# Graph attention and top-2 experts on one core: routing's products padded, the last group's experts summed in one bank, the end reordered

## The chip, the cores and the metric

The kernel runs on one core of a Trainium2 chip. The metric is device time in microseconds (us) of one execution. All data are float32.

## The reference, cut to what matters

x is 64 graphs of 128 nodes with 128 features, adj is 64 masks of 128 x 128. The program is two residual layers, each on the layer norm of x.

```python
# layer 1, for each graph b
v, q, k = relu(xn @ Wv + bv), relu(xn @ Wq + bq), relu(xn @ Wk + bk)
att = softmax((q @ k.T) * adj - NEG * (1 - adj))
x = x + relu((att @ v) @ Wo + bo)
# layer 2: routing is by graph, on the mean over its nodes
logits = mean(xl, axis=1) @ Wr + br              # 64 x 8
rw = softmax(logits)
scale = where(load > capacity, capacity / load, 1)   # load: rw summed over the graphs, times 128
top_w, top_i = top_k(softmax(rw * scale), 2); top_w = softmax(top_w)
# experts, for each graph b and its two experts e with weights w
h_e = gelu(xl @ W1[e] + b1[e])                   # 128 -> 256
out = sum_e w_e * (h_e @ W2[e] + b2[e])          # 256 -> 128
x = x + layernorm(out + xl) * gamma + beta
```

## The kernel before, in words

**Layer 1** is a software pipeline over the groups (`step` in each engine's block). It ends on TensorE with eleven filler products (`keep_busy`, line 1001: ones by ones, 256 columns, read by nobody), the transposes of the second last group's xl, and the column sums of the last group (line 1006).

**Routing** is one chain between TensorE, VectorE and ScalarE, stepwise: means by Wr (1015), transposes of the last group's xl (1017), the sum over the graphs (1019), then the top two, then `spread`: the diagonals `picked_diag` (64 rows, written on VectorE by `diagonal`, 780) are multiplied by ones, so that every partition gets each graph's expert indices (1031) and weights (1033); last the dense weights are transposed (1035) to `denseT` with 8 rows. Fillers stand at 1022 and 1032 (one each), 1037 has none (`WARM`, line 41). From the indices VectorE makes the tables `w1_at` and `w2_at` (line 794), which engines load into registers (`places`). ScalarE loads Gelu's table (567) and copies the chosen W1 of the first two graphs (575).

**Experts.** For each graph `hidden` makes four products of 128 columns (1066), ScalarE applies Gelu in four activations (587), and `experts` makes four products with W2, read from `w2_sb` at the two places of the graph (1077): two of them are added up in each half of a PSUM bank, one half for each expert. `experts` runs two graphs behind `hidden` (`LAG`), so the TensorE order is hidden of graph b, experts of graph b − 2. `first_bias2` (1038) stands behind the first hidden half: one product makes b2 weighted for all graphs, four more make the first group's into a bank. SP writes the former to DRAM and loads it back spread over the partitions, group by group (`b2bc`), with ScalarE's queue. SP's queue also copies the W1 of each graph into one of twelve buffers (`pick`, line 325), two copies a graph, from the third graph on, and stores finished groups.

**VectorE in the second half**: for each graph two weighted additions from the bank to `xl_res` (`z_of`, 833: one for each expert), statistics (841), aggregation (847), `centre` (853) and `finish` (862). GpSimd makes rstd (440, 443), adds the biases of b2 (428) and beta (432). In a loop these go by pairs of graphs; for the last four graphs they are written out (884 to 912). The last store is SP's, of graph 63 (354); graph 62 goes by ScalarE's queue (607).

Of the kernel before, what the change touches and what calls it, by code (L numbers as in the profile page):

```python
# [22 lines left out]
ALU = mybir.AluOpType  # L23
# [3 lines left out]
P = 128  # L27
G = 4
# [10 lines left out]
WARM = (9, 11, 1, 1, 0)  # L39
# [28 lines left out]
def build(nc, x, adj, Wv, bv, Wk, bk, Wq, bq, Wo, bo, Wr, br, W1, b1, W2, b2, gamma, beta, out):  # L68
# [26 lines left out]
    with ctx:  # L95
# [23 lines left out]
        b2_sb = sb("b2_sb", [E, D])  # L119
# [41 lines left out]
        picked_diag = sb("picked_diag", [GRAPHS, 2 * TOP, GRAPHS])  # L161
# [5 lines left out]
        denseT = sb("denseT", [E, GRAPHS])  # L167
# [4 lines left out]
        hT = sb("hT", [P, G, TOP * FC * P])  # L172

# [35 lines left out]
        first_picked = sem("first_picked")  # L209
        w1_moved = [sem(f"w1_moved{j}") for j in range(PICKS)]  # L210
# [46 lines left out]
        def _(sp):  # L257
# [40 lines left out]
            sp.dma_start(b2_sb[:, :], b2).then_inc(late_w_in, 16)  # L298
# [62 lines left out]
        def _(pool):  # L361
# [11 lines left out]

            def normalise(dst, g, par, ln, ready):
# [46 lines left out]
            for s in range(-2, GROUPS + 3):  # L421
                step(0, s)

# [41 lines left out]
        def _(act):  # L465
# [132 lines left out]

            for g in range(GROUPS):
                for j in range(G):  # L600
                    gelu(g, j)
                if g == 0:
                    act.wait_ge(bias2_out, 16)
                if g + 2 < GROUPS:
                    load_bias2(g + 2)
# [6 lines left out]
        def _(dve):  # L612
# [165 lines left out]
            dve.wait_ge(ident_ready, 1)  # L778

            def diagonal(lo):  # L780

                return vec.tensor_tensor(
                    picked_diag[:, lo:lo + TOP, :], repeat(ident[0:GRAPHS, 0:GRAPHS], TOP),
# [26 lines left out]
            vec.tensor_copy(denseT[:, :], b_s[0:E, 0:GRAPHS]).then_inc(route_dve, 1)  # L810
# [11 lines left out]
            def z_of(b, k):  # L822
# [8 lines left out]
                else:  # L831
# [3 lines left out]
                                         ALU.mult, ALU.add).then_inc((z0_done, z_done)[k], 1)  # L835

# [47 lines left out]
            z_of(last, 0)  # L884
            z_stats(last - 1)
            aggregate(last // 2 - 1)
            z_of(last, 1)
            centre(last - 2)
            z_of(last + 1, 0)
            centre(last - 1)  # L890
            z_stats(last)
            z_of(last + 1, 1)
            finish(last - 2)
            z_stats(last + 1)
            finish(last - 1)
            aggregate(last // 2)
            z_of(last + 2, 0)
            centre(last)
            z_of(last + 2, 1)
            centre(last + 1)  # L900
            z_stats(last + 2)
            finish(last)
            aggregate(last // 2 + 1)
            finish(last + 1)
            centre(last + 2)
            z_of(last + 3, 0)
            finish(last + 2)
            z_of(last + 3, 1)
            z_stats(last + 3)
            aggregate(last // 2 + 2)  # L910
# [5 lines left out]
        def _(pe):  # L916
# [100 lines left out]
            transposes(b_t, last_xl, xlT_in_psum)  # L1017
            pe.wait_ge(route_dve, 3)
# [5 lines left out]
            def spread(dst, lo, step):  # L1024

                pe.wait_ge(route_dve, step)
                nc.tensor.matmul(dst[:, 0:TOP * GRAPHS], ones[0:GRAPHS, 0:P],
# [5 lines left out]
            spread(b_t, 0, 18)  # L1033
            pe.wait_ge(route_dve, 21)
# [97 lines left out]
```

## Time and profile before

| | |
|---|---|
| median of 3 runs | 263.54 us (262.68 to 263.66) |
| the profiled execution | 262.93 us |
| its span, first to last instruction | 261.1 us |
| mean granted clock of TensorE | 0.968 of full speed |
| TensorE busy | 245.5 us (94%) |
| VectorE busy | 205.1 us (79%) |
| ScalarE, GpSimd busy | 175.5 us (67%), 172.8 us (66%) |

In the views, PE is TensorE's products, PEld its weight loads, DVE VectorE, ACT ScalarE, POOL GpSimd, SP SyncE; SPq and ACTq are their queues, where DMAs are issued. Times of a row count from the start of the span. The ends of products are modelled, so the pitch from one start to the next is the safer measure of them.

### The profile page before, as it was taken

Reading aid. Unit: us, or ns where it says so; the run is one execution under the profiler, and the core shown is the slowest. Engines: PE = TensorE matmul, PEld = TensorE weight load, DVE = VectorE, ACT = ScalarE, POOL = GpSimd, SP = SyncE. Lnnn points to the kernel's source line nnn. Section 1 sums busy time; section 2 is a strip of 40 time slices with the busy share of each in tenths; the row PEclk is TensorE's granted clock in tenths of the full one; section 3 lists DMA queues with packets and bytes.
Section 4 is the critical chain, followed back from the end, with each engine's and each line's share of the span. In section 5 each row is a group of like instructions: output and inputs, shape, how many; then the busy total and the mean of one; then the engine's idle time right before and its main releaser. Section 6 shows DMA issues by size and latency. Waiting matters only on the chain.

```text
span 261.1 us, 6700 instructions
## 1 busy us (share of the span) xinstructions
PE 245.5 (94%) x1774; PEld 213.7 (82%) x1774; DVE 205.1 (79%) x883; ACT 175.5 (67%) x556; POOL 172.8 (66%) x312
## 2 busy tenths in 40 slices
PE   8799999999999999979699999999999999999980
PEld 6467777777777777758469999999999999999980
DVE  3355878988888877786731699999999999999995
ACT  1368989989999999982353666666666666666640
POOL 6886499899999999648010555566655566655553
PEclk9999999999999999999856999999999999999997
DMA  6733323443332222482125676766767776877412
GB/s 199 188 107 77 111 80 98 147 126 118 123 121 82 84 80 84 158 243 76 49 82 176 207 227 210 230 224 193 216 204 235 239 233 204 237 229 222 115 36 80
DMA packets 50331, 40.15 MB, mean 154 GB/s; under 512 B 3691, under 2 KB 45766, under 8 KB 50294
## 3 DMA queue, kind: packets, MB, share of 16 engines
q1 hardware_dynamic: 48000, 35.77, 43.5%
q10 hardware_dynamic: 2198, 3.75, 5.3%
q8 instruction: 16, 0.26, 0.5%
q0 software_dynamic: 96, 0.20, 0.2%
q14 instruction: 21, 0.17, 0.2%
HBM read 14.90 MB, written 4.23 MB: 73 GB/s over the span
## 4 chain that ended last, share of the span: by engine, by line
PE 77%; DVE 7%; POOL 6%; issue 3%; ACT 3%; DMA 1%; POOLq 0%; SPq 0%; DVEq 0%; ACTq 0%
PE bank_q L1066 6%; PE bank_k L1066 6%; PE bank_p L1066 6%; PE bank_v L1077 6%; PE bank_w L1077 5%; PE bank_y L1066 5%; PE bank_t L1077 5%; PE bank_s L1077 5%; PE bank_q L984 4%; PE bank_v L984 4%; PE bank_k L984 4%; PE bank_w L942 4%; PE bank_s L942 4%; PE bank_y L942 4%; PE bank_p L934 4%
## 5 line engine op out<-in xcount | busy, mean ns | idle before, releaser
L862 DVE SCALAR_TENSOR_TENSOR x_res<-xl_res,rstd,x_res 128x128 f32<-128x128 f32 x64 | 35.8, 594 | 1.0 <-POOL rstd L443 0.8
L440 POOL TENSOR_SCALAR z_var<-mv 128x2 f32<-128x2 f32 (+1 forms) x33 | 6.5, 196 | 43.0 <-DVE mv L847 43.0
L395 POOL TENSOR_TENSOR rstd<-ln_var,neg_half 128x8 f32<-128x8 f32 (+1 forms) x21 | 28.3, 1349 | 0.0
L378 POOL TENSOR_SCALAR xn<-x_res,neg_mean,rstd 128x128 f32<-128x128 f32 x64 | 27.7, 448 | 0.5
L432 POOL TENSOR_TENSOR x_res<-x_res,beta_bc 128x512 f32<-128x512 f32 x16 | 21.6, 1350 | 9.3 <-DVE w_bc L807 9.3
L378 POOL TENSOR_SCALAR xl<-x_res,neg_mean,rstd 128x128 f32<-128x128 f32 x60 | 26.0, 447 | 1.6
L587 ACT ACTIVATE hT<-bank_k,w_pick 128x128 f32<-128x128 f32 x64 | 18.3, 368 | 13.2 <-PE bank_k L1066 13.2
L428 POOL TENSOR_TENSOR xl_res<-xl_res,b2bc 128x512 f32<-128x512 f32 x15 | 20.3, 1357 | 9.1 <-DMA b2bc<-bias_scratch 9.1
L587 ACT ACTIVATE hT<-bank_q,w_pick 128x128 f32<-128x128 f32 x64 | 18.2, 368 | 11.9 <-PE bank_q L1066 11.9
L587 ACT ACTIVATE hT<-bank_y,w_pick 128x128 f32<-128x128 f32 x64 | 18.3, 368 | 10.7 <-PE bank_y L1066 10.7
L587 ACT ACTIVATE hT<-bank_p,w_pick 128x128 f32<-128x128 f32 x64 | 18.3, 368 | 10.2 <-PE bank_p L1066 10.2
L443 POOL TENSOR_TENSOR rstd<-z_var,neg_half 128x2 f32<-128x2 f32 (+1 forms) x33 | 23.0, 697 | 2.7
L484 ACT ACTIVATE prob<-score,neg_max 128x128 f32<-128x128 f32 x64 | 24.8, 390 | 0.0
L853 DVE SCALAR_TENSOR_TENSOR xl_res<-xl_res,mv,gamma_bc 128x128 f32<-128x128 f32 x64 | 22.8, 356 | 0.0
L494 ACT ACTIVATE bank_y<-bank_y,rden 128x128 f32<-128x128 f32 x64 | 17.9, 354 | 1.5 <-PE bank_y L942 1.5
L1066 PE MATMUL bank_q<-xlT_res,w_pick 128*128 128x128 f32 x128 | 17.9, 285 | 0.4 <-ACT w_pick L575 0.4
L942 PE MATMUL bank_y<-vw,probT 128*128 128x128 f32 x128 | 17.1, 276 | 1.1 <-DVE x_res L668 1.1
L841 DVE BATCH_NORM_STATS2 stats<-xl_res 128x6 f32<-128x128 f32 x64 | 18.1, 282 | 0.0
L1066 PE MATMUL bank_k<-xlT_res,w_pick 128*128 128x128 f32 x128 | 17.9, 285 | 0.0
L1066 PE MATMUL bank_p<-xlT_res,w_pick 128*128 128x128 f32 x128 | 17.8, 284 | 0.0
L942 PEld LDWEIGHTS bank_y<-vw,probT 128*128 128x128 f32 x128 | 15.7, 192 | 2.5 <-ACT probT L518 1.4
L942 PE MATMUL bank_w<-wo_sb,vT 128*128 128x128 f32 x128 | 17.1, 277 | 0.3 <-ACT vT L475 0.3
(131 smaller groups left out, 677.6 us busy)
## 6 DMA issues: line engine op xcount, KB each, us to landing
w_pick<-w_sb SPq DMA_DIRECT2D x124, 129.0 KB, 2.7
x_res<-in_x SPq DMA_DIRECT2D x16, 256.0 KB, 3.6
adj_sb<-in_adj SPq DMA_DIRECT2D x16, 256.0 KB, 3.2
xl_res<-xl SPq DMA_DIRECT2D x16, 256.0 KB, 2.3
out<-x_res SPq DMA_DIRECT2D x15, 256.0 KB, 3.1
b2bc<-bias_scratch ACTq DMA_DIRECT2D x14, 256.0 KB, 3.6
w_sb<-in_L_ffn_W SPq DMA_DIRECT2D x1, 1024.0 KB, 5.7
b2bc<-bias_scratch SPq DMA_DIRECT2D x1, 256.0 KB, 3.5
```

The lines of the kernel that those rows point to most:

```text
L378: op = nc.gpsimd.tensor_scalar(dst[:, j * D:(j + 1) * D], graph(x_res, g * G + j), neg_mean[:, par, at:at + 1], rstd[:, par, at:at + 1], A ...
L395: nc.gpsimd.tensor_tensor(rstd[:, par, lo:hi], ln_var[:, par, lo:hi], neg_half[:, lo:hi], ALU.pow).then_inc(ln_ready, 1)
L432: nc.gpsimd.tensor_tensor(by_graph(group(x_res, g)), by_graph(group(x_res, g)), repeat(beta_bc[:, :], G), ALU.add).then_inc(shifted, 1)
L443: nc.gpsimd.tensor_tensor(rstd[:, par, cut], z_var[:, par, cut], neg_half[:, cut], ALU.pow).then_inc(z_rstd_ready, 1)
L484: last = nc.scalar.activation(prob[:, j * P:(j + 1) * P], score[:, j * P:(j + 1) * P], ACT.Exp, scale=-1.0, bias=neg_max[:, par, j:j + 1], ...
L587: last = nc.scalar.activation(hT[:, j, at:at + P], h_banks[j][:, at:at + P], ACT.Gelu, bias=w1_pick[:, b % PICKS, k, FF + f:FF + f + 1])
L853: vec.scalar_tensor_tensor(graph(xl_res, b), graph(xl_res, b), mv[:, b // G % 2, b % G, 0:1], gamma_bc[:, :], ALU.subtract, ALU.mult).then ...
L862: vec.scalar_tensor_tensor(graph(x_res, b), graph(xl_res, b), rstd[:, b // G % 2, b % G:b % G + 1], graph(x_res, b), ALU.mult, ALU.add).th ...
L942: op = nc.tensor.matmul(dst[:, cut], left[:, cut], right[:, cut] if right.shape[-1] == GD else right, start=True, stop=True)
L984: nc.tensor.matmul(dst[:, :], w[:, :], xnT[:, :], start=True, stop=True).then_inc(done, 1)
L1066: op = nc.tensor.matmul(h_banks[j][:, at:at + P], w1_pick[:, b % PICKS, k, f * P:(f + 1) * P], graph(xlT_res, b), start=True, stop=True)
L1077: op = nc.tensor.matmul(y_banks[j][:, k * D:(k + 1) * D], hT[:, j, (k * FC + f) * P:(k * FC + f + 1) * P], w2_sb[:, bass.ds(at[k] + f * D, ...
```

## The change

- **Fillers and rows in routing.** `WARM` becomes (9, 11, 4, 3, 1, 1): one filler after the transposes of the last xl, four in place of one behind the sum over the graphs, three in place of one behind the first spread, one each before and behind the small transpose. `picked_diag`, `denseT` and `b2_sb` get 128 rows; the rows that hold nothing are zeroed on GpSimd, and the products take all 128. SP waits for the zeroing before it loads b2, VectorE before it writes the first diagonal.
- **The last group's experts.** While ScalarE works on group 14, it also writes the W2 of the last four graphs, multiplied by their weights, to `w2_own` (eight activations of 256 columns). TensorE adds all four products of such a graph up in one place of its bank (`last_experts`), and VectorE adds that in one step (`z_of_last`).
- **Order.** TensorE does experts of graph 60 before the hidden halves of 62 and 63. VectorE's written-out end has a new order.

```diff
-WARM = (9, 11, 1, 1, 0)
+WARM = (9, 11, 4, 3, 1, 1)
...
-        b2_sb = sb("b2_sb", [E, D])
+        b2_sb = sb("b2_sb", [P, D])
-        picked_diag = sb("picked_diag", [GRAPHS, 2 * TOP, GRAPHS])
+        picked_diag = sb("picked_diag", [P, 2 * TOP, GRAPHS])
-        denseT = sb("denseT", [E, GRAPHS])
+        denseT = sb("denseT", [P, GRAPHS])
+        w2_own = sb("w2_own", [P, G, TOP, FC * D])
...
@@ block.sync
-            sp.dma_start(b2_sb[:, :], b2).then_inc(late_w_in, 16)
+            sp.wait_ge(rows_cleared, 1)
+            sp.dma_start(b2_sb[0:E, :], b2).then_inc(late_w_in, 16)
@@ block.gpsimd, behind the loads of Wq, Wk, Wv
+            nc.gpsimd.memset(b2_sb[:, :], 0.0).then_inc(rows_cleared, 1)
@@ block.gpsimd, behind layer 1's last step
+            nc.gpsimd.memset(picked_diag[:, :, :], 0.0).then_inc(rows_cleared, 1)
+            nc.gpsimd.memset(denseT[:, :], 0.0).then_inc(rows_cleared, 1)
@@ block.scalar
+            def own_w2(j, at):
+
+                b = GRAPHS - G + j
+                for k in range(TOP):
+                    nc.scalar.activation(w2_own[:, j, k, :],
+                                         w2_sb[:, bass.ds(at[j * TOP + k], FC * D)], ACT.Identity,
+                                         scale=w_bc[:, k, b:b + 1]).then_inc(w2_own_ready, 1)
             for g in range(GROUPS):
+                if g == GROUPS - 2:
+                    act.wait_ge(experts_ready, 3)
+                    act.wait_ge(w2_in, 16)
+                    at = places(mybir.EngineType.Activation, w2_at, GRAPHS - G, G, FC * D)
                 for j in range(G):
                     gelu(g, j)
+                    if g == GROUPS - 2:
+                        own_w2(j, at)
@@ block.vector, routing
+            dve.wait_ge(rows_cleared, 3)
...
@@ block.vector, the end
+            def z_of_last(b):
+
+                dve.wait_ge(e_in_psum, b + 1)
+                if b % G == 0:
+                    dve.wait_ge(res_ready, b // G)
+                vec.tensor_tensor(graph(xl_res, b), graph(xl_res, b), y_banks[b % G][:, 0:D],
+                                  ALU.add).then_inc(z_done, 1)
...
             last = GRAPHS - 4
-            z_of(last, 0)
             z_stats(last - 1)
             aggregate(last // 2 - 1)
-            z_of(last, 1)
+            z_of_last(last)
             centre(last - 2)
-            z_of(last + 1, 0)
             centre(last - 1)
             z_stats(last)
-            z_of(last + 1, 1)
             finish(last - 2)
+            finish(last - 1)
+            z_of_last(last + 1)
             z_stats(last + 1)
-            finish(last - 1)
             aggregate(last // 2)
-            z_of(last + 2, 0)
+            z_of_last(last + 2)
+            z_stats(last + 2)
+            aggregate(last // 2 + 1)
             centre(last)
-            z_of(last + 2, 1)
+            z_of_last(last + 3)
+            z_stats(last + 3)
+            aggregate(last // 2 + 2)
             centre(last + 1)
-            z_stats(last + 2)
             finish(last)
-            aggregate(last // 2 + 1)
             finish(last + 1)
             centre(last + 2)
-            z_of(last + 3, 0)
             finish(last + 2)
-            z_of(last + 3, 1)
-            z_stats(last + 3)
-            aggregate(last // 2 + 2)
             centre(last + 3)
             finish(last + 3)
@@ block.tensor, routing
             transposes(b_t, last_xl, xlT_in_psum)
+            keep_busy(b_v, WARM[5])
...
-                nc.tensor.matmul(dst[:, 0:TOP * GRAPHS], ones[0:GRAPHS, 0:P],
+                nc.tensor.matmul(dst[:, 0:TOP * GRAPHS], ones[:, 0:P],
...
             spread(b_t, 0, 18)
+            keep_busy(b_v, WARM[4])
...
-                                          denseT[:, j:j + 1].broadcast_to([E, P]), b2_sb[:, :],
+                                          denseT[:, j:j + 1].broadcast_to([P, P]), b2_sb[:, :],
...
@@ block.tensor, the end
+            def last_experts(j):
+
+                b = GRAPHS - G + j
+                pe.wait_ge(gelu_done, b + 1)
+                pe.wait_ge(w2_own_ready, TOP * (j + 1))
+                pe.wait_ge(z_done, b - G + 1)
+                for n in range(TOP * FC):
+                    op = nc.tensor.matmul(y_banks[j][:, 0:D], hT[:, j, n * P:(n + 1) * P],
+                                          w2_own[:, j, n // FC, n % FC * D:(n % FC + 1) * D],
+                                          start=(n == 0), stop=(n == TOP * FC - 1))
+                op.then_inc(e_in_psum, 1)
...
-            for g in range(2, GROUPS):
+            for g in range(2, GROUPS - 1):
                 group_step(g, True)
-            at = places(mybir.EngineType.PE, w2_at, GRAPHS - LAG, LAG, FC * D)
-            for n in range(LAG):
-                experts(GRAPHS - LAG + n, G - LAG + n, at[n * TOP:(n + 1) * TOP])
+            last = GROUPS - 1
+            at = places(mybir.EngineType.PE, w2_at, last * G - LAG, LAG, FC * D)
+            for j in range(LAG):
+                hidden(last, j)
+                experts(last * G + j - LAG, (j - LAG) % G, at[j * TOP:(j + 1) * TOP])
+            last_experts(0)
+            hidden(last, 2)
+            hidden(last, 3)
+            for j in range(1, G):
+                last_experts(j)
```

## Rows read from the trace of the kernel before

**Rows 1.** The page: TensorE's granted clock in 40 slices, in tenths of full speed.
```profile
PEclk9999999999999999999856999999999999999997
```

**Rows 2.** The chain that ended last: start us, us, what; start of the experts.
```profile
133.29 2.05 PE bank_q L1066 x8
...
135.96 2.00 PE bank_s L1045 x8
...
142.90 0.89 PE bank_y L1066 x8
```

**Rows 3.** Windows: stretch, length, busy us (count) PE, PEld, DVE, ACT, POOL; PEclk, DMA share, GB/s.
```profile
126.00:128.00 2.00, 1.28 (x11) 0.92 (x10) 0.94 (x7) 0.87 (x3) 0.00 (x0) 1.00 0.34 131
128.00:130.00 2.00, 0.84 (x3) 0.44 (x4) 1.59 (x11) 0.58 (x3) 0.00 (x0) 0.65 0.00 0
130.00:142.00 12.00, 11.40 (x44) 9.31 (x45) 3.28 (x14) 5.49 (x16) 1.26 (x1) 0.50 0.31 103
```

**Rows 4.** The end: timeline of VectorE and GpSimd, and of the chain one TensorE row (250.99).
```profile
250.43 0.34 DVE L833 SCALAR_TENSOR_TENSOR xl_res<-bank_v,w_bc,xl_res 128x128 f32<-128x128 f32 x1
250.99 0.91 PE bank_w L1077 x8
...
256.46 0.35 DVE L862 SCALAR_TENSOR_TENSOR x_res<-xl_res,rstd,x_res 128x128 f32<-128x128 f32 x1 [0.24 <-issue]
256.73 0.35 DVE L833 SCALAR_TENSOR_TENSOR xl_res<-bank_t,w_bc,xl_res 128x128 f32<-128x128 f32 x1
257.11 0.29 DVE L841 BATCH_NORM_STATS2 stats<-xl_res 128x6 f32<-128x128 f32 x1
257.44 0.18 DVE L847 BATCH_NORM_AGGREGATE mv<-stats 128x2 f32<-128x6 f32 x1
...
258.14 0.55 POOL L443 TENSOR_TENSOR rstd<-z_var,neg_half 128x1 f32<-128x1 f32 x1
258.78 0.35 DVE L862 SCALAR_TENSOR_TENSOR x_res<-xl_res,rstd,x_res 128x128 f32<-128x128 f32 x1 [0.78 <-POOL rstd L443]
```

**Rows 5.** Timeline of routing: start us, us, engine, line, operation, out<-in, count [idle before <-releaser].
```profile
119.31 4.91 PE L920 MATMUL bank_v<-ones 128*128 128x256 f32 x22
...
126.60 0.66 PE L934 MATMUL bank_t<-ident,xl 128*128 128x128 f32 x4
...
127.72 0.28 PE L1019 MATMUL bank_s<-rt,r 64*64 64x8 f32 x2 [0.47 <-DVE r L765]
...
129.78 0.79 PE L1027 MATMUL bank_w<-picked_diag,ones 64*128 64x128 f32 x2 [1.16 <-DVE picked_diag L782]
...
130.48 1.28 ACT L567 ACT_TABLE_LOAD   x1
...
130.61 0.48 DVE L794 TENSOR_SCALAR w_at<-bank_w 1x128 int32<-1x128 f32 x2 [0.48 <-PE bank_w L1027]
...
131.56 0.28 DVE L782 TENSOR_TENSOR picked_diag<-ident,picked 64x128 f32<-64x128 f32 x1
...
131.77 1.34 ACT L575 ACTIVATE w_pick<-w_sb 128x258 f32 x4
...
132.39 0.16 DVE L805 TENSOR_TENSOR rt<-rt 64x8 f32<-64x8 f32 x1
```

**Rows 6.** Timeline: a clearing on GpSimd at the start, VectorE's last normalisation of layer 1.
```profile
0.87 0.32 POOL L363 MEMSET ones<- 128x258 f32 x1
...
123.90 1.12 DVE L732 TENSOR_SCALAR xl<-x_res,neg_mean,rstd 128x128 f32<-128x128 f32 x4 [1.81 <-POOL rstd L395]
```

**Rows 7.** SP's queue: timeline of its DMAs, and the W1 copies of graph 8 alone.
```profile
136.30 0.49 SPq L339 DMA_DIRECT2D bias_scratch<-bias  x1
137.49 2.42 SPq L325 DMA_DIRECT2D w_pick<-w_sb  x4
...
L325 SPq DMA_DIRECT2D w_pick<-w_sb x2: 486/502/518, 143.9 to 144.5; - x2
...
DMA to landing us min/median/max: 3.2/3.6/4.1
```

**Rows 8.** Timeline: ScalarE's activations of one graph in the last group.
```profile
247.46 1.14 ACT L587 ACTIVATE hT<-bank_k,w_pick 128x128 f32<-128x128 f32 x4 [0.65 <-PE bank_k L1066]
```

More of the change, by code:

```diff
@@ L209, in build @@
         first_picked = sem("first_picked")
+        w2_own_ready = sem("w2_own_ready")
+        rows_cleared = sem("rows_cleared")
         w1_moved = [sem(f"w1_moved{j}") for j in range(PICKS)]
@@ L778, in _ @@
             dve.wait_ge(ident_ready, 1)
+            dve.wait_ge(rows_cleared, 3)
             def diagonal(lo):
                 return vec.tensor_tensor(
-                    picked_diag[:, lo:lo + TOP, :], repeat(ident[0:GRAPHS, 0:GRAPHS], TOP),
+                    picked_diag[0:GRAPHS, lo:lo + TOP, :], repeat(ident[0:GRAPHS, 0:GRAPHS], TOP),
                     picked[:, lo:lo + TOP].unsqueeze(2).broadcast_to([GRAPHS, TOP, GRAPHS]),
@@ L809, in _ @@
             dve.wait_ge(route_pe, 5)
-            vec.tensor_copy(denseT[:, :], b_s[0:E, 0:GRAPHS]).then_inc(route_dve, 1)
+            vec.tensor_copy(denseT[0:E, :], b_s[0:E, 0:GRAPHS]).then_inc(route_dve, 1)
             dve.wait_ge(route_pe, 6)
```

## The prediction

> **What bounds the kernel now.** I read the page first: of the engines in the table above TensorE is by far the busiest, and its granted clock is at full speed (2.4 GHz) in all but a few of the forty slices [rows 1]. So a part that TensorE waits for, or runs slowly in, is worth its whole length; a part beside it is worth nothing. Then the chain of waits, in order of time. In the second half it is TensorE alone: one half-step (four products of 128 columns, two instructions each) takes 0.89 us, so one graph, a hidden half and an expert half, takes 1.79. But at the start of that half the same half-steps take 2.05 and 2.00 us [rows 2]. The windows say why: the granted clock is 1.00 until 128, then falls, and is 0.50 (1.2 GHz) from 130 to 142, where the short steps begin. Before it fell TensorE had worked 1.28 us of two, much of it on small products, and then 0.84 of two [rows 3]. This is the routing, where TensorE waits for VectorE and ScalarE in turns. Last I read the timeline at the end: the chain's last whole half-step of TensorE starts at 250.99, two more follow, so it is done at 253.68; VectorE's last result is out at 258.78 + 0.35 = 259.13, 5.45 us later [rows 4]. So there are two places to win: the slow clock, and the tail.
>
> **The clock.** From the first hidden half at 133.29 to the half-step at 142.90 the chain holds 9.61 us of TensorE work [rows 2]: four half-steps (q, k, p, v; 32 instructions) and the ten of the first bias. At 0.89 us per eight, 42 instructions take 4.67 us. A clock that stays up gives **4.9 us**.
>
> Does it stay up? The change adds fillers: one after the transposes at 126.60, four in place of one after 127.72, three in place of one after the first spreading product, and one each around the small transpose. A filler costs 4.74/11 = 0.43 us at full clock, from the eleven in a row [rows 5] (4.91 less the modelled end of the last). Do they fit their gaps? The transposes end near 127.03, one filler later it is 127.46, and the next product is at 127.72: free. Four from 127.94 take 1.72 and end at 129.66; the spread waits for VectorE's diagonal until 129.78 [rows 5]: free by 0.1. The padding to 128 rows costs no time: the bias products of 8 rows take the same 2.00 us as hidden ones of 128 [rows 2]. At full clock the spread is over 0.45 us sooner than now (its two instructions need about 0.3 us instead of 0.8), so VectorE's index tables start at 130.16 instead of 130.61 [rows 5]. Three fillers then end at 131.3, before the second diagonal (131.56 + 0.28 − 0.45 = 131.4). VectorE's last routing step moves from 132.39 to 131.94, and with it the small transpose and the table load of TensorE's queue that stands before the first hidden half: 132.85 instead of 133.29, **0.45 us**. ScalarE doesn't undo this: its picks for the first graph are two of four copies that start at 131.77 after the table load and go at 0.32 us, so they are there at 132.5 [rows 5].
>
> A gap is thus filled, not removed, and between 124.1 (end of the eleven fillers) and 127.0 nothing is added. The trace shows the clock at 1.00 past the transposes at 126.60, up to 128, and its fall only after them [rows 3, 5]. The Trainium skill, "TensorE: Matmul & The Clock Gate", Part 4, says that transposes don't count as TensorE work for the clock in the way that products do; by it this stretch would be as bare as a wait, the fall could come before the four fillers, and the sum would be that of the first rival.
>
> **The zeroing.** b2_sb is cleared on GpSimd right after its weight DMAs; ones, twice its size, took 0.32 us there [rows 6], and GpSimd then waits for x's statistics: nothing. SP's new wait for it is passed long before SP comes to b2: nothing. picked_diag and denseT are cleared after GpSimd's last step, when it has nothing to do until the experts; at some 0.4 us in all they run beside VectorE's last normalisation at 123.90, which is on the chain [rows 6]. Ends: nothing, or the 0.3 us for which a GpSimd instruction of that size could hold VectorE. I take nothing, since VectorE's new wait comes 5 us later.
>
> **What is late next.** With TensorE 5.3 us earlier, graphs come sooner than their W1 copies. SP copies the first two (graphs 2 and 3), waits for bias2, writes it, reads its table and goes on with graph 4. bias2 is ready when the second bias product is: now SP's write is at 136.30 [rows 7]; it comes earlier by 0.45 for the start, by 2.05 − 0.89 = 1.16 for the first hidden half and by some 0.25 for the bias product behind it, 1.86 in all, while TensorE comes 5.35 earlier in the end. So the lead of the copies shrinks by 3.5 us. The tightest is graph 8: its copies are issued at 143.9 and 144.5 and land 3.2 and 4.1 us later, at 148.6 [rows 7]; its hidden half stands ten half-steps behind graph 3's of 142.90 [rows 2], at 151.8. The lead of 3.2 becomes −0.3. Graph 6 keeps some 0.5, if the two bias2 loads that now lie closer together don't slow it. Ends: no stall, or 1.2 us (a landing of the slow kind for graphs 6 and 8 both). I take **0.3 us** lost. Later SP makes good its lead: four copies took 2.42 us [rows 7], so eight and a table load take under 6 of the 7.15 us of a group.
>
> **Pre-weighted W2.** ScalarE does eight copies of 256 columns in group 14, two per graph. The nearest row is 258 columns, 1.34 us for four [rows 5], pitch 0.32: 0.64 per graph. ScalarE has 0.65 idle before each graph's activation [rows 8], and the activations' own pitch leaves 0.1 more; the one table load in front (under 0.7 us, SP's gap from 136.79 to 137.49 with the same in it [rows 7]) delays the first activation by no more than that. TensorE reads an activation result 1.4 us or more after it is there (two graphs' lag less the activation's 1.14), also for graph 60 in its new place. So nothing, on TensorE. Its own work stays the same: four products accumulate in one bank instead of two and two; the order changes, the sum doesn't.
>
> **The tail.** VectorE loses four of eight weighted additions and gets a new order. Its pitch is 0.27 (256.46 to 256.73); a step that needs the one before costs more: 0.38 from the addition to its statistics, 0.33 on to the aggregation [rows 4]. Walked through from 250.43, where VectorE leaves its loop [rows 4]: statistics 59, aggregation, addition 60, two centrings, statistics 60, two finishes reach 252.6; graph 61's addition, statistics and aggregation 253.5; 62's and a centring 254.6; 63's addition, statistics, aggregation 255.4; then centre, finish, finish, centre, finish, centre, finish: 257.46. The aggregation of graph 63 starts at 255.28, so GpSimd's 0.26 + 0.28 + 0.64 (z_var, the step to rstd, and rstd as from 258.14 to 258.78 [rows 4]) is done at 256.46, hidden under those seven steps; today it is bare for 0.78 us. Gain 259.13 − 257.46 = **1.7 us**. Ends: 1.0 (the four additions at 0.25 alone), and 3.2, if the chain alone counted: 253.68 + 0.38 + 0.33 + 0.26 + 0.28 + 0.64 + 0.35 = 255.92. I take the walk. The stores after the last finish (2.0 us to the span's end) stay.
>
> **Sum.** 261.10 − 0.45 − 4.9 + 0.3 − 1.7 = 254.35 us of span. The profiled execution took 262.93, 1.83 more than its span: 256.2. It was 0.6 under the median of the three runs; without the slow stretch runs should lie closer together, so I stay near the profiled one: **256.3 us**.
>
> **Rivals.** (1) The clock falls all the same, just before the four fillers, and comes back among them. Then four fillers take 3.45 us instead of 1.72 and the first spread is 1.7 us late: 257.9. If the next three run slow too, the second spread comes at 134.5 instead of 131.4: 3.1 us, 259.3. For it: the thin stretch before 127 is untouched. Against: the clock of now was still up at 128 [rows 3]. By the Trainium skill's sentence on transposes (same title, Part 4) it would be this one. Chance 0.25.
> (2) The copies of W1 become the bound for graphs 6 to 9 beyond what I took: up to 0.9 more, 257.2. Chance 0.10.
> (3) Slower: the fillers run at the slow clock and it doesn't come back before the experts. Place: routing's fillers, queued ahead of the spreads on TensorE. Price: the experts start 3.1 us later than now and lose the same 4.9: 262.93 + 3.1 − 1.7 = 264.3. It decides when the slow stretch goes on for over 7 us after the experts' start (1.4 us of later start against 4.9 − 3.5), as it does now, from 133.29 to 142. Against: today's stretch before recovery held waits and 8-row products; the fillers and padding are there instead. Chance 0.04.
> (4) The tail gains nothing, as the copies on ScalarE need a second function table: a load is 1.28 us [rows 5], two per graph, 10.2 us in group 14 less 1.4 of slack: 265. Plain copies ran after the Gelu load with no new one [rows 5]; chance 0.02.
>
> **Numbers.** The forecast itself has 0.59. The range goes from 254.6 (tail at 3.2) to 259.2 (all but the worst of rival 1). A measurement of this kernel tells 0.5%, 1.3 us, from no change: faster by more 0.94, within 0.02, slower 0.04.
>
> **What would show it.** Right: granted clock 1.00 from 124 to the last matmul; 0.89 us for the first hidden half; it starts near 132.9; VectorE's bare wait for rstd at the end gone, and 3.8 us from the last matmul to the last finish. Wrong: a stretch at 0.50 with fillers of 0.86 us, TensorE waiting for w_pick at graphs 6 to 9, table loads on ScalarE in group 14, or VectorE's steps in the tail at more than 0.3 us each.

## The result and the profile after

The changed kernel took 258.66 us in the median of four runs (257.76 to 260.11), beside 263.11 us (262.50 to 263.66) for the kernel before in the same session: ratio 0.983, 95% interval 0.9807 to 0.9855. Run again unchanged beside other kernels, it took 257.97 us (257.19 to 259.84) against 263.06, ratio 0.980 (0.9767 to 0.984). So it is faster by some 4.5 to 5 us. The forecast of 256.3 had the direction and the range (254.6 to 259.2) right; its point was 2.4 us short of the first median and 1.7 short of the second, and the profiled execution (260.11) lies outside the range.

The profiled execution is the slowest of its four, 260.11 us with a span of 258.3. The page's clock line, in 40 slices as in [rows 1], shows a dent of one slice in place of three (the 7 in the last slice there lies behind TensorE's last product):

```profile
PEclk9999999999999999999989999999999999999999
```

The windows (columns as in [rows 3]) place it. The clock is up to 128, low until 131.5, and up from then on, where the kernel before had it at 0.50 from 130 to 142:

```profile
126.00:128.00 2.00, 1.71 (x13) 1.21 (x12) 1.02 (x7) 0.81 (x3) 0.00 (x0) 1.00 0.34 131
128.00:130.00 2.00, 2.00 (x7) 1.62 (x8) 1.55 (x11) 0.52 (x4) 0.00 (x0) 0.52 0.00 0
130.00:132.00 2.00, 2.00 (x8) 1.71 (x7) 0.28 (x2) 1.70 (x3) 0.00 (x0) 0.62 0.00 0
132.00:134.00 2.00, 1.98 (x10) 1.30 (x9) 1.80 (x10) 1.06 (x4) 0.00 (x0) 1.00 0.00 0
```

The timeline of the same place, for TensorE and one row of VectorE (132.02), answers to [rows 5] and [rows 2]:

```profile
128.10 3.66 PE L949 MATMUL bank_v<-ones 128*128 128x256 f32 x8
131.60 0.39 PE L1057 MATMUL bank_w<-picked_diag,ones 128*128 128x128 f32 x2
...
132.02 0.48 DVE L819 TENSOR_SCALAR w_at<-bank_w 1x128 int32<-1x128 f32 x2 [1.71 <-PE bank_w L1057]
...
134.84 1.05 PE L1098 MATMUL bank_q<-xlT_res,w_pick 128*128 128x128 f32 x8
...
139.86 1.06 PE L1098 MATMUL bank_y<-xlT_res,w_pick 128*128 128x128 f32 x8
140.76 1.06 PE L1109 MATMUL bank_w<-w_sb,hT 128*128 x8
142.24 1.16 PE L1098 MATMUL bank_q<-xlT_res,w_pick 128*128 128x128 f32 x8 [0.42 <-DMA w_pick<-w_sb]
143.23 1.06 PE L1109 MATMUL bank_s<-w_sb,hT 128*128 x8
145.19 1.16 PE L1098 MATMUL bank_k<-xlT_res,w_pick 128*128 128x128 f32 x8 [0.91 <-DMA w_pick<-w_sb]
```

Three things are to be seen. The four fillers (eight instructions) ran at the slow clock and took some 3.5 us, so the first spread started at 131.60 instead of 129.78, VectorE sat idle for 1.71 us for it, and the experts began at 134.84 instead of 133.29. From there to the fourth hidden half (graph 3) it is 139.86 − 134.84 = 5.02 us instead of 9.45. And two hidden halves, of graphs 4 and 5, waited for their copies of W1: a pitch of 1.48 and 1.96 us where 0.89 is due.

The 9.45 is 142.74 − 133.29 by the timeline of the kernel before, which has this row for graph 3's hidden half:

```profile
142.74 1.06 PE L1066 MATMUL bank_y<-xlT_res,w_pick 128*128 128x128 f32 x8
```

The chain's row for it, 142.90 in [rows 2], begins only where the half-step before it ends, so the prediction's 9.61 is 0.16 too long. Here and below starts are taken from timelines alone.

SP's queue, to be read beside [rows 7], shows where those copies stood, its view of line 330 how long they took to land, and the last row who waited:

```profile
133.99 1.89 SPq L330 DMA_DIRECT2D w_pick<-w_sb  x3
136.61 0.49 SPq L344 DMA_DIRECT2D bias_scratch<-bias  x1
137.80 3.72 SPq L330 DMA_DIRECT2D w_pick<-w_sb  x4
141.56 0.60 SPq L351 DMA_DIRECT2D b2bc<-bias_scratch  x1
...
L330 SPq DMA_DIRECT2D w_pick<-w_sb x3: 518/521/1815, 138.4 to 141.0; - x3
...
  PE bank_k L1098: 0.9, 1
...
DMA to landing us min/median/max: 3.5/3.8/4.2
```

They are the first behind SP's wait for bias2 (written at 136.61); one of them took 1.8 us to issue, and the three of this view landed 3.5 to 4.2 us after their issue, where those of 134 took 2.0 to 2.1.

Last the end, to be read beside [rows 4] (TensorE's last half-step, VectorE, GpSimd's last rstd):

```profile
251.60 1.06 PE L1122 MATMUL bank_t<-w_own,hT 128*128 128x128 f32 x8
...
253.43 0.28 DVE L867 TENSOR_TENSOR xl_res<-xl_res,bank_t 128x128 f32<-128x128 f32 x1
...
254.07 0.18 DVE L880 BATCH_NORM_AGGREGATE mv<-stats 128x2 f32<-128x6 f32 x1
...
254.89 0.56 POOL L453 TENSOR_TENSOR rstd<-z_var,neg_half 128x1 f32<-128x1 f32 x1
...
255.97 0.35 DVE L895 SCALAR_TENSOR_TENSOR x_res<-xl_res,rstd,x_res 128x128 f32<-128x128 f32 x1
```

At the pitch of 0.89 TensorE is done at 252.49 and VectorE at 256.32: 3.83 us of tail, and no wait for rstd in front of the last finish. Before, by the same measure, the tail was 5.62 us: TensorE's last half-step there is this row of its timeline, 0.17 us earlier than the prediction had counted on from the chain's 250.99:

```profile
252.62 1.06 PE L1077 MATMUL bank_t<-w_sb,hT 128*128 x8
```

The spans then balance, in us: start of the experts +1.55; the first half-steps 5.02 − 9.45 = −4.43; waits for copies +1.86 (from graph 3's hidden half to the last half-step it is 251.60 − 139.86 = 111.74, before 252.62 − 142.74 = 109.88); tail −1.79. Sum −2.81, measured 258.3 − 261.1 = −2.8. The profile of the unchanged repeat, f1, has no fall of the clock before TensorE is done: its experts begin at 133.29, waits cost 249.38 − 138.31 − 109.88 = 1.19, and its span is 256.1. Only 0.5 of the 1.19 lies at graphs 5 and 6 (142 to 145). The other 0.7 lies at three hidden halves far behind bias2, at 194.31, 216.02 and 226.95 (graphs 34, 46 and 52), each behind copies that took 3.8 to 4.3 us to land. Timelines of f1, TensorE and two of SP's stores, nine groups apart:

```profile
138.31 1.06 PE L1098 MATMUL bank_y<-xlT_res,w_pick 128*128 128x128 f32 x8
...
144.08 1.16 PE L1098 MATMUL bank_p<-xlT_res,w_pick 128*128 128x128 f32 x8
...
194.31 1.16 PE L1098 MATMUL bank_p<-xlT_res,w_pick 128*128 128x128 f32 x8
...
216.02 1.16 PE L1098 MATMUL bank_p<-xlT_res,w_pick 128*128 128x128 f32 x8
...
249.38 1.06 PE L1122 MATMUL bank_t<-w_own,hT 128*128 128x128 f32 x8
...
167.91 0.59 SPq L337 DMA_DIRECT2D out<-x_res  x1
...
236.10 0.59 SPq L337 DMA_DIRECT2D out<-x_res  x1
```

SP took (236.10 − 167.91) / 9 = 7.58 us a group there, more than TensorE's 7.15, so the lead of the copies shrank again (7.10 in the first profile, 7.23 in f2's, where no later half-step is late).

### The profile page after: what moved, and what is told of

The parts are those of the page before. It is cut to its first block, busy times and chain, and to the rows that moved or that the text cites. A ratio compares the mean times of both kernels' runs of the same rounds, so it can differ in the third digit from the quotient of the medians.

```text
span 258.3 us, 6733 instructions
## 1 busy us (share of the span) xinstructions
PE 245.0 (95%) x1790; PEld 213.1 (83%) x1790; DVE 204.5 (79%) x879; ACT 178.3 (69%) x564; POOL 173.6 (67%) x315
## 4 chain that ended last, share of the span: by engine, by line
PE 75%; DVE 8%; POOL 6%; issue 3%; DMA 3%; ACT 2%; SPq 2%; POOLq 0%; DVEq 0%; ACTq 0%
PE bank_k L1098 5%; PE bank_t L1109 5%; PE bank_q L1098 5%; PE bank_s L1109 5%; PE bank_y L1098 5%; PE bank_v L1109 5%; PE bank_w L1109 5%; PE bank_p L1098 5%; PE bank_q L1013 4%; PE bank_v L1013 4%; PE bank_k L1013 4%; PE bank_w L971 4%; PE bank_s L971 4%; PE bank_y L971 4%; PE bank_p L963 4%
## 5 line engine op out<-in xcount | busy, mean ns | idle before, releaser
L895 DVE SCALAR_TENSOR_TENSOR x_res<-xl_res,rstd,x_res 128x128 f32<-128x128 f32 x64 | 36.9, 614 | 0.3 <-issue 0.3
L886 DVE SCALAR_TENSOR_TENSOR xl_res<-xl_res,mv,gamma_bc 128x128 f32<-128x128 f32 x64 | 21.8, 342 | 0.0
L1098 PE MATMUL bank_k<-xlT_res,w_pick 128*128 128x128 f32 x128 | 17.0, 276 | 0.9 <-DMA w_pick<-w_sb 0.9
L1098 PE MATMUL bank_q<-xlT_res,w_pick 128*128 128x128 f32 x128 | 17.0, 276 | 0.4 <-DMA w_pick<-w_sb 0.4
L1013 PE MATMUL bank_q<-xnT,wq_sb 128*128 128x512 f32 x32 | 16.5, 597 | 0.7 <-ACT xnT L521 0.7
```

The lines of the kernel that those rows point to most:

```text
L886: vec.scalar_tensor_tensor(graph(xl_res, b), graph(xl_res, b), mv[:, b // G % 2, b % G, 0:1], gamma_bc[:, :], ALU.subtract, ALU.mult).then ...
L895: vec.scalar_tensor_tensor(graph(x_res, b), graph(xl_res, b), rstd[:, b // G % 2, b % G:b % G + 1], graph(x_res, b), ALU.mult, ALU.add).th ...
L1013: nc.tensor.matmul(dst[:, :], w[:, :], xnT[:, :], start=True, stop=True).then_inc(done, 1)
L1098: op = nc.tensor.matmul(h_banks[j][:, at:at + P], w1_pick[:, b % PICKS, k, f * P:(f + 1) * P], graph(xlT_res, b), start=True, stop=True)
```

## The experiments

The theory to be tested: what the forecast missed is TensorE waiting for W1 copies, because SP's wait for bias2 stands in front of them, plus a clock that still falls in some executions. The rivals: the waits cost nothing in the end, as the tail is bound by VectorE; the clock alone makes the difference; the padding does nothing, or does it all; the order of the end gives the gain, not the saved additions. All kernels compute the whole output. Medians, and ratios to the kernel before, measured beside them:

| kernel | us | ratio (95%) |
|---|---|---|
| f1 as changed | 257.97 | 0.980 (0.9767 to 0.984) |
| e1 bias2 by ScalarE | 257.84 | 0.979 (0.9759 to 0.9829) |
| e2 without the new fillers | 260.23 | 0.988 (0.9846 to 0.9916) |
| e3 without the padding | 260.12 | 0.987 (0.9829 to 0.9911) |
| e4 with the old end | 260.39 | 0.987 (0.9836 to 0.991) |
| f2 = e1 and one more filler | 256.73 | 0.976 (0.9728 to 0.9793) |
| f3 = e1 without the new fillers | 259.31 | 0.984 (0.9817 to 0.9871) |
| f4 new order, two additions a graph | 260.45 | 0.989 (0.9864 to 0.9919) |
| g1 = f2 again | 257.12 | 0.978 (0.9751 to 0.9812) |
| g2 = f2 without the padding | 257.80 | 0.979 (0.9765 to 0.9812) |
| g3 = f2 with the old end | 258.62 | 0.982 (0.9795 to 0.984) |
| g4 copies ahead of bias2 on SP | 259.15 | 0.984 (0.9815 to 0.9863) |

e1 to e4 were measured beside one another, and so were f1 to f4 and g1 to g4.

**e1: bias2 goes by ScalarE's queue.** SP's wait, its write and its one load are gone from SP; ScalarE issues them after its first and second graph's activations.

```diff
-            sp.wait_ge(bias2_ready, 1)
-            sp.dma_start(bias2_dram, bias2[:, :]).then_inc(bias2_out, 16)
...
+                    if g == j == 0:
+                        act.wait_ge(bias2_ready, 1)
+                        act.dma_start(bias2_dram, bias2[:, :]).then_inc(bias2_out, 16)
+                    if g == 0 and j == 1:
+                        act.wait_ge(bias2_out, 16)
+                        load_bias2(1)
```

> The changed kernel, but bias2 is written to DRAM by ScalarE's queue behind graph 0's activations, and its first load stands there behind graph 1's; SP goes on with the W1 copies of graph 4 without a wait. Theory A (the shortfall against the forecast is TensorE's wait for the W1 copies of graphs 4 and 5, 2.0 us in the profile of the changed kernel): the two waits go, about 256.7 us, and 255.2 in runs in which the clock does not fall. Theory B (the shortfall is the clock, which still falls for one stretch of 3.4 us in routing and makes the experts start 1.7 us late): nothing changes, 258.7 us.

In e1's profile no half-step is late for W1 by more than 0.1 us. The window 128 to 130 shows a full clock under the same fillers, the timeline puts graph 4's hidden half at 140.13, and the view of SP's copies has the slow landings still there, even longer:

```profile
128.00:130.00 2.00, 2.00 (x11) 1.56 (x11) 1.55 (x11) 0.52 (x4) 0.00 (x0) 1.00 0.00 0
...
140.13 1.06 PE L1096 MATMUL bank_q<-xlT_res,w_pick 128*128 128x128 f32 x8
141.92 1.06 PE L1096 MATMUL bank_k<-xlT_res,w_pick 128*128 128x128 f32 x8
...
L330 SPq DMA_DIRECT2D w_pick<-w_sb x4: 518/518/533, 138.0 to 139.9; - x4
...
DMA to landing us min/median/max: 2.8/4.5/5.1
```

So the landing is not what the edit mends; the copies are issued one behind the other from 133.11 on, and the lead covers it. From graph 3's hidden half to the last half-step it takes 110.07 us (f1: 111.07), and its span is 255.1 (f1: 256.1). The medians alone, 257.84 and 257.97, don't tell the two kernels apart, and e1's lies between the two that were expected (256.7 and 258.7).

**e2: the new fillers out, the padding stays.**

```diff
-WARM = (9, 11, 4, 3, 1, 1)
+WARM = (9, 11, 1, 1, 0, 0)
```

> The changed kernel with the fillers of before (one and one, none around the small transpose); padding, pre-weighted W2 and the new end stay. If the fillers hold the clock: it falls as in the kernel before, the first half-steps of the experts take 2.0 us again, no wait for the W1 copies, and only the tail's 1.65 us is left of the gain: 261.4 us. If the padding to 128 rows does it alone: about 258.7 us or less, with the clock up in the experts.

The clock falls at 126.86 and stays down for 10.2 us, over the first expert half-steps. Windows of e2:

```profile
126.00:128.00 2.00, 1.68 (x10) 1.18 (x10) 1.02 (x7) 0.55 (x3) 0.00 (x0) 0.71 0.34 131
128.00:130.00 2.00, 1.40 (x4) 0.66 (x4) 1.49 (x10) 0.82 (x4) 0.00 (x0) 0.50 0.00 0
...
136.00:138.00 2.00, 2.00 (x14) 1.82 (x13) 0.49 (x2) 0.81 (x4) 0.00 (x0) 0.73 0.07 16
138.00:140.00 2.00, 2.00 (x20) 2.00 (x20) 0.49 (x1) 1.31 (x6) 0.00 (x0) 1.00 0.39 130
```

That is shorter than before (128.6 to 142.3, 13.7 us), and it holds over runs: the mean clock of e2's six is 0.975 to 0.979, f3's six have 0.974 to 0.986, and no run of the kernel before is above 0.970. So the padding alone is worth something. e2 is 3.2 us under the kernel before, of which the tail has 1.8. Neither of the expected times (261.4; 258.7 or less) came out: the padding does a part, and e2 loses 1.1 us to late copies (110.99 us from graph 3's hidden half to the last half-step), which were expected not to wait.

**e3: the padding out, the fillers stay.** picked_diag, denseT and b2_sb have 64, 8 and 8 rows again, nothing is cleared, and the products take those rows.

```diff
-                nc.tensor.matmul(dst[:, 0:TOP * GRAPHS], ones[:, 0:P],
+                nc.tensor.matmul(dst[:, 0:TOP * GRAPHS], ones[0:GRAPHS, 0:P],
...
-                                          denseT[:, j:j + 1].broadcast_to([P, P]), b2_sb[:, :],
+                                          denseT[:, j:j + 1].broadcast_to([E, P]), b2_sb[:, :],
```

> The changed kernel with the products of 64 and 8 rows of before, and no zeroing; fillers and end stay. If rows that hold nothing do not matter for the clock: 258.7 us, as the changed kernel. If they do: the clock falls in more of the executions or for longer, 259 to 261 us, with the bias products of 8 rows at the slow clock.

260.12 us; the clock fell at 127.17 for 3.4 us and was back before the experts, as in the changed kernel's profile. 8-row bias products behind it did not hold it down. The median is 1.5 and 2.2 us above the changed kernel's two, neither of them measured beside it, and the intervals of the ratios overlap: not settled here, so it was asked again in g2.

**e4: the end of the kernel before** (`z_of` twice a graph, the old order, no w2_own).

> The changed kernel with the end of the kernel before (two weighted additions a graph, no weighting on ScalarE, experts of the last group in the old order); routing as changed. If the end is worth what the two profiles show (5.45 less 3.83 us from the last product to the last result): 1.6 us slower than the changed kernel, 260.3 us. If pre-weighting on ScalarE costs TensorE something in group 14: less than that, down to 0.

Tail in the profile 5.6 us instead of 3.8, as before; 260.39 us, 1.7 and 2.4 above the changed kernel's two medians, which were not measured beside it. So nothing shows that the gain of the end is lost elsewhere; g3 asks it again.

**f1: the changed kernel again**, beside f2 to f4.

> The changed kernel once more, unaltered, as the measure for the three others of this call on the same chip: 258.7 us, with TensorE waiting 1 to 2 us for W1 copies among graphs 4 to 8, and the clock falling in some executions for 3.4 us.

257.97 us, with no fall of the clock in its profile; the waits for W1 are smaller than in the first profile (1.19 us in all) but there, and more than half of them stand where the theory doesn't put them.

**f2: e1 and one more filler**, behind the last of layer 1's steps, so that TensorE works while VectorE's last normalisation is out.

```diff
             step(0, GROUPS + 2)
+            keep_busy(b_v, 1)
```

> The first experiment (bias2 by ScalarE's queue) with one more filler between the last transposes of layer 1 and the column sums, where TensorE waits for VectorE. If the stretch that holds only transposes is what lets the clock fall in some executions: it falls in fewer of them, a median nearer to the best 257.1 of the first experiment, 257.3 us. If not: 257.8 us, as the first experiment. If the filler delays the column sums: up to 0.4 more.

256.73 us, five of six runs within 256.4 to 256.9, all below f1's fastest (257.19); the sixth took 258.4 at a mean clock of 0.987. Its timeline has nothing but work from the first hidden half to the last product:

```profile
133.09 1.05 PE L1097 MATMUL bank_q<-xlT_res,w_pick 128*128 128x128 f32 x8
...
138.11 1.06 PE L1097 MATMUL bank_y<-xlT_res,w_pick 128*128 128x128 f32 x8
...
247.99 1.06 PE L1121 MATMUL bank_t<-w_own,hT 128*128 128x128 f32 x8
```

From 138.11 to 247.99 it is 109.88 us, as in the kernel before, where f1 took 111.07 and the first profile of the change 111.74. f2 differs from f1 in two things, the queue and the filler; what each gives of the 1.2 us is not shown.

**f3: e1 without the new fillers.**

> The first experiment (bias2 by ScalarE's queue) with the fillers of before. Theory A (the clock's gain is given back to the W1 copies): where the copies do not bind, the fillers are worth more than in the changed kernel (there 1.6 us, 260.2 less 258.7): the slow clock costs its 3 us here, 260.5 us. Theory B (copies do not matter): the fillers are worth the same 1.6 us: 259.4 us.

259.31 us; the clock falls at 128.69 for 10.2 us, no product waits for W1. That is theory B's time (259.4), not A's (260.5). Against e1, not measured beside it, the fillers are worth 1.5 us, no more than in the changed kernel (260.23 − 258.66 = 1.6); against f2, which has one filler more, 259.31 − 256.73 = 2.6. So f3 doesn't show that the copies took back the fillers' gain; e2 has late copies (1.1 us) without the fillers too.

**f4: the new order with two weighted additions a graph.**

```diff
-            z_of_last(last + 3)
+            z_of(last + 3, 0)
+            z_of(last + 3, 1)
```

> The changed kernel with the new order of the end, on TensorE and VectorE, but two weighted additions a graph and no weighting on ScalarE. If the four additions saved are the larger part of the end's gain: 1.0 us slower than the changed kernel, 259.7 us, and 4.8 us from the last product to the last result. If the order alone brings it: 258.9 us, 4.0 us.

Timeline of f4's end, for TensorE, VectorE and GpSimd:

```profile
249.09 1.06 PE L1089 MATMUL bank_t<-w_sb,hT 128*128 x8
...
251.90 0.73 DVE L842 SCALAR_TENSOR_TENSOR xl_res<-bank_t,w_bc,xl_res 128x128 f32<-128x128 f32 x2
...
253.55 0.55 POOL L451 TENSOR_TENSOR rstd<-z_var,neg_half 128x1 f32<-128x1 f32 x1
...
254.89 0.35 DVE L871 SCALAR_TENSOR_TENSOR x_res<-xl_res,rstd,x_res 128x128 f32<-128x128 f32 x1
```

The tail is 255.24 − 249.98 = 5.26 us, more than the 4.8 that was expected. So of the 1.8 us gained at the end the order alone gives 5.62 − 5.26 = 0.36, the four saved additions the other 1.4: a `z_of` pair takes 0.73 here, the one sum 0.28 in the changed kernel. rstd was no longer in front of the last finish in f4 either; with VectorE busy without a gap, hiding it wins little. The median is 2.5 us above f1's, beside which it was measured, and the tail explains 1.4 of that; the spans of the two profiles, neither with a fall, differ by 1.1 (257.2, 256.1). The rest stays open.

**g1: f2 again.**

> The fastest so far (bias2 by ScalarE's queue, one more filler before the column sums), unaltered, as the measure for the two that follow: 256.7 us.

257.12 us; three of six runs at 256.7 to 256.8, one at 257.4, and two above 258.3 with a lower mean clock (0.990 and 0.989, the others 0.994 to 0.998). The extra filler doesn't rule the fall out, and that it makes it rarer is not shown: by time and mean clock it is one run of six in f2 and two of six here, and in e1 (258.8 at 0.990, 258.6 at 0.988) two of six as well.

**g2: f2 without the padding.**

> The fastest so far with the products of 64 and 8 rows of before and without the zeroing. If the rows that hold nothing do not matter where the fillers stand: 256.7 us, and as few falls of the clock. If they do: the clock falls in most executions, 1.5 us each time, 258.2 us.

257.80 us, interval overlapping g1's. With the fillers in, the padding's effect is not shown. Both unpadded profiles have a fall of 3.4 us, and in both the tail is 4.2 us instead of 3.8: VectorE stands still for 0.63 us instead of 0.26 before the finishes of graphs 58 and 59, and the profile names nothing that it waited for. The reason stays open.

**g3: f2 with the old end.**

> The fastest so far with the end of the kernel before. From the profiles so far (5.61 us from the last product's start to the last result with the old end, 3.80 with the new one): 1.8 us more, 258.5 us.

258.62 us, 1.5 above g1, beside which it was measured: the end's gain on a kernel almost without copy waits (0.2 us in g1's profile, 0.3 in g3's).

**g4: SP copies graphs 4 and 5 before it waits for bias2**; its load of the biases stands behind graph 7's copies.

```diff
-            sp.wait_ge(bias2_ready, 1)
-            sp.dma_start(bias2_dram, bias2[:, :]).then_inc(bias2_out, 16)
             for b in range(G, GRAPHS):
...
                 if b == G + 1:
+                    sp.wait_ge(bias2_ready, 1)
+                    sp.dma_start(bias2_dram, bias2[:, :]).then_inc(bias2_out, 16)
+                if b == G + 3:
```

> The changed kernel with SP's queue in another order only: the W1 copies of graphs 4 and 5 before its wait for bias2, and the load of bias2's second group behind the copies of graph 7. Theory A (TensorE waits because the copies start behind bias2): the wait goes without ScalarE's queue too, 257.3 us against 258.0 to 258.7. Rival: the wait only moves to bias2, which now lands later for graph 4's additions, and nothing is gained: 258 us or more.

259.15 us, the rival's time. In the profile the clock is up and the waits for W1 are down to 0.5 us (110.41; f1: 1.19), and its span is still 256.2 us, as f1's (256.1). GpSimd and VectorE at the start of the experts, and the end, in g4's timeline:

```profile
146.27 1.27 POOL L439 TENSOR_TENSOR xl_res<-xl_res,b2bc 128x512 f32<-128x512 f32 x1 [12.32 <-DMA b2bc<-bias_scratch]
...
148.70 1.56 DVE L896 SCALAR_TENSOR_TENSOR x_res<-xl_res,rstd,x_res 128x128 f32<-128x128 f32 x2 [3.84 <-issue]
...
248.64 1.06 PE L1123 MATMUL bank_t<-w_own,hT 128*128 128x128 f32 x8
...
253.90 0.35 DVE L896 SCALAR_TENSOR_TENSOR x_res<-xl_res,rstd,x_res 128x128 f32<-128x128 f32 x1
```

GpSimd sat for 12.3 us in front of the late biases (8.7 in f1); the rstd of the first graphs is queued behind that on GpSimd, and VectorE lost 3.8 us. It can hardly make that good: between 160 and 231.4 it is busy 70.63 of 71.40 us. So a hundred microseconds later the tail is 254.25 − 249.53 = 4.7 us instead of 3.8; f2 has VectorE busy for 67.11 of the same 71.40. The wait had only changed its place, from TensorE to VectorE: 0.7 us less in copies, 0.9 more in the tail. The median is 2.0 above g1's, but that is not the price of the place alone: four of the six runs have a mean clock of 0.986 to 0.989, as g2's and g3's profiled runs, in which it fell, and g1 differs by a filler too.

What the twelve together say of the first theory goes by one measure, from graph 3's hidden half to the last half-step, 109.88 us in the kernel before. With bias2 on SP the profiles have 111.74 (first), 111.91 (e4), 111.07 (f1), 111.01 (f4), 110.99 (e2), 110.41 (g4) and 110.22 (e3); with it on ScalarE's queue 109.88 (f2, g2), 109.89 (f3), 110.07 (e1, g1) and 110.19 (g3). That is shown in the traces, one execution of each. That it is worth about 1 us of time rests on these profiles and on f2 against f1, which differ by a filler too, not on e1's median; and why f1 lost 0.7 us far behind bias2 the theory doesn't say.

## Why the prediction was right or wrong

Change of each step against the kernel before, in us: as predicted, in f1's profile, whose clock did not fall, and in the first profile of the change.

| step | predicted | f1 | first profile |
|---|---|---|---|
| experts start | −0.45 | 0.00 | +1.55 |
| first half-steps | −4.9 | −4.43 | −4.43 |
| waits for W1 copies | +0.3 | +1.19 | +1.86 |
| tail | −1.7 | −1.80 | −1.79 |
| sum, from a span of 261.1 | 254.35 | 256.06 | 258.29 |

The last row is the measured spans, 256.1 and 258.3. So in f1 the forecast's miss is the copies (0.9), the clock and the start (0.5 each), in the first profile the start (2.0) and the copies (1.6); the tail was right.

**Clock, 4.9 us: right in kind, 4.4 in size.** The stretch of before was 9.45, not 9.61, and the 42 instructions take 5.02, not 4.67: the first hidden half and the bias products behind it take 135.43 − 133.09 = 2.34 us in f2, where 18 instructions at 0.111 are 2.0. The fillers' own sum held: at full clock, in f1, the first spread starts at 129.95, 2.06 us after the sum over the graphs, as before (129.78 − 127.72).

**Does it stay up? Both answers came true.** Rival 1 (chance 0.25) is what the first profile shows, down to its numbers: four fillers at the slow clock (3.45 forecast, some 3.5 measured), the first spread 1.65 us later than in f1 (1.7 forecast), the next three at full speed again. f1's profile of the same kernel has no fall. Over runs of one kernel the time doesn't follow the mean clock alone: of the first four runs the one at 0.999 took 258.63 and the one at 0.994 took 257.76, so the clock is not the whole spread; and the mean takes in the time behind TensorE's last product too, so that f1's profiled execution has 0.994 without a fall and the first one 0.992 with it. The prediction drew on the Trainium skill's "TensorE: Matmul & The Clock Gate", Part 4 (transposes don't count like products); the runs neither bear that out nor exclude it, since the fall at 128.09 came after the transposes in one execution, and the same transposes passed without one in f1.

**Start 0.45 earlier: not seen.** In f1 the experts start at 133.29, as before. There all of routing is 0.17 us later (its sum over the graphs at 127.89; in f4 it is at 127.66, and the experts start at 133.06), so 0.17 of the 0.45 is gained. The spread at full clock gave 0.30 where 0.45 was counted: the second one comes at 131.76, 0.31 earlier by that measure, but the small transpose behind the new filler at 132.61, as before: of the 0.31 some 0.14 is lost there. A filler that is free for the engine can still stand in front of a product that somebody waits for.

**W1 copies, 0.3 us (bounds 0 and 1.2): the term that was mis-sized most**, with 1.2 measured in f1 and 1.9 in the first profile. The mechanism was argued right (bias2 comes earlier by less than TensorE does, so the lead shrinks, rival 2; SP's write of bias2 came 1.24 earlier in f1, at 135.06, where 1.86 was counted), the place and size were not; so rival 2 (chance 0.10) came true beside rival 1, at other graphs than it named. I looked at graph 8, whose copies landed late before. Bound were graphs 4 and 5 in the first profile, the first two behind the wait for bias2, and 5 and 6 in f1: one issue of 1.8 us (1.65 in f1) and landings of 3.5 to 4.2 came just there. The upper bound should have been that slow landing at the copies with the least lead. The sentence "Later SP makes good its lead" failed too: it counts eight copies and a table load, under 6 us a group, and leaves out SP's store of each group (0.6) and issues of 1.4 to 2.1 us (in six of nine groups); with them f1's SP takes 7.58 us a group, more than TensorE's 7.15, and 0.7 us is lost there.

**Pre-weighted W2, nothing: right.** ScalarE's timeline in group 14 has the two copies of a graph in what was idle time [rows 8], with no table load among them, and no product waits:

```profile
237.51 1.14 ACT L597 ACTIVATE hT<-bank_q,w_pick 128x128 f32<-128x128 f32 x4 [0.64 <-PE bank_q L1098]
238.53 0.92 ACT L613 ACTIVATE w_own<-w_sb,w_bc 128x256 f32 x2
239.32 1.16 ACT L597 ACTIVATE hT<-bank_k,w_pick 128x128 f32<-128x128 f32 x4
```

So rival 4 (another function table) is out. **Zeroing, nothing: right**; VectorE's last normalisation takes the same 1.12 us as in [rows 6]. **Tail, 1.7 us: right** (1.8), by the walk; the bounds 1.0 and 3.2 were not needed. g3 has it as 1.5 in the medians. **Rival 3** (the experts themselves at the slow clock) needs the fillers to fail; without them, in e2 and f3, the slow stretch did reach 10.2 us.

**What gave the gain**, by parts: without fillers the padding shortens the slow stretch from 13.7 to 10.2 us (e2, f3), about 1.4 us of time (e2: 3.2 less 1.8 for the tail); the new fillers 1.6 to 2.3 (e2 against the changed kernel's two medians, not measured beside it), or 2.6 (f3 against f2, which has one more); the end 1.5 to 1.8; 1.2 to 1.9 us went into waits for W1 copies. With bias2 on ScalarE's queue and one more filler the kernel takes 256.73 and 257.12 us, below the medians of both kernels of this case.

## What to carry to other kernels

When a slow stretch of one engine is mended, the whole feed of that engine has to be re-dated: for each queue take the transfers just behind a wait, and give them the slowest landing that the trace shows anywhere, not the usual one. Before a wait in a queue is moved out of the way, follow what is behind it on the engine that gets it: here one place cost nothing that the profiles show (ScalarE's queue), and the other lost 0.9 us at the end for 0.7 saved in copies, because a delay of VectorE lasted to the end for want of slack. Count all that a queue does in one round, stores and slow issues too, against the round of the engine that it feeds. Put fillers into gaps only as far as the next product that somebody waits for, and count on the clock to fall in some executions all the same.

## What the runs showed of the hardware that was not expected

- The same program, with the same fillers, had a clock fall at 128.09 in one profiled execution and none in another (f1). No row shows what decides it.
- Around the start of the experts, some copies of 129 KB land 3.5 to 5.1 us after their issue instead of 2.0, in all four profiles looked at for this (changed, f1, e1, f2), and in three of them (not e1) one issue on SP takes 1.65 to 1.8 us instead of 0.52. It happens later as well: over all copies of the first profile the landing takes 2.0, 2.6 and 5.5 us (shortest, median, longest), and the longest issue 1.97. In the changed kernel the DMA view of 138.4 to 139.0 has one load of instructions there, which held one of the sixteen DMA engines for 17% of 16 × 0.6 us, 1.6 us:

```profile
q8 instruction: 1, 0.02, 17.0%
```

The Trainium skill, "DMA: Bandwidth & Descriptors", "Why a DMA increments its semaphore by 16 and not by 1", says that the data are there only when all sixteen parts have reported. That would make one occupied engine enough to hold a copy back, and the trace agrees as far as it goes; that the load is the cause was not tried, and in e1 the slowest landings lie beside loads of the biases too.
- A delay of 3.8 us on VectorE, at 148, was still 0.9 us at the end (g4).
